# Transposes of attention groups and normed rows by DMA, head 0 projected two tiles at a time, y fetched a tile ahead

## The chip, the cores and the metric

The kernel runs on the 8 cores of one Trainium2 chip as one program. The metric is the device time of the slowest core in microseconds (us). Each core has its own matrix engine (TensorE, PE in the rows; PEld is its weight load), vector engine (DVE), scalar engine (ACT), GpSimd (POOL) and sync engine (SP), and 16 DMA engines. Every engine takes its instructions in program order, and waits in front of an instruction until the semaphores that it names are reached. Transfers that cast float32 weights to bf16 are issued by POOL, all others by SP.

## The reference, cut to what matters

```python
x = x + layernorm(attn(layernorm(x)))      # x: [4, 2048, 2048]
x = x + layernorm(ffn(layernorm(x)))
# attn, 16 heads of 128 channels, causal:
attn = softmax(mask(q @ k.T / sqrt(128)));  av = attn @ v
gate = sigmoid(q @ gate_w.T + gate_b)       # per head, 128 x 128
out  = concat_heads(av * gate) @ o_w.T
# ffn, 5632 inner channels:
hdn = silu((t @ gate_w.T) * gate_s) * ((t @ up_w.T) * up_s)
out = (hdn @ down_w.T) * down_s
```

## The kernel before

Two cores share one of the four batch entries, in tiles of 128 rows. The even core (`RoleA`) owns query tiles 0 to 8 and needs key tiles 0 to 8; the odd core (`RoleB`) owns query tiles 9 to 15 and needs all 16 key tiles. Tile names begin with `a_` or `b_` accordingly. All engines' instruction streams are written out by one Python pass, so the order of the code is the order on each engine.

**Prologue** (`prologue`, L810). For each row tile `t`: SP loads 1 MB of `x` (`load_x`), DVE takes the statistics (`x_stats`), ACT writes the normed tile as bf16 (`scale`, L425), PE transposes it in 16 blocks of 128x128 into PSUM (`back`, L433), and DVE and ACT copy one half each to `h1T`. Between the transposes of two tiles PE gets projection work of head 0: one tile of V of the heads 0 and 1 (`gen_v`, two tiles behind), and then matmuls of K and Q (`gen_k`, `gen_q`) from the generator `work`, as far as the counter `debt` allows. K and Q go in groups of `KGROUPS` and `GROUPS`: three tiles on the even cores, four (and for Q four and three) on the odd ones; a group is taken up only once its last tile is there. Weights come by casting transfers, started when a certain tile of `x` has landed (`weights`).

**Attention** (`attention`, L765). Per head, units of four 128x128 score blocks: 12 on an even core, 23 on an odd one. PE computes the scores, DVE adds a bias (L638), ACT takes the exponential (L645), and two units later PE multiplies with V (`values`). In between PE works off the projections of the next head (`fillers`). When the last key of a group of up to three query tiles is done, `close` (L674) divides by the row sums (DVE, L684 and L685, into `avn`). A small job, at the earliest three calls of `pop_small` later (two calls a unit), then transposes the group's tiles on PE into PSUM bank 5 (L693) and multiplies by the gate into `gat` (DVE, L698). Small jobs stand in one list, first in, first out. There are two `avn` buffers; where the job before the previous one is still outstanding, `close` runs small jobs at once.

**Output projection** (`out_proj`, L904). Per own tile 64 matmuls of 512 columns; `o_norm` (L944) normalizes, adds `x` (`load_xb`), stores the row sum `y2` to DRAM (`spill`), and ACT writes the second norm to `h2b`. `h2_turn` (L979) transposes it on PE in 16 blocks through two PSUM banks, copied by DVE and ACT into `h2T`: tile 0 in the middle of tile 2's matmuls, the others after the matmuls of the next tile but the last, which is transposed inside the feed-forward.

**Feed-forward and end.** `ffn` and `down` (six column blocks) are matmuls on `h2T` and `hdn`. `last_pass` (L1164) computes the last 512 columns tile by tile, takes the row statistics, loads `y2` back into the place of the tile's `hdn` (`load_y`, after the tile's matmuls) and finishes the tile before in `finish` (L1211: ACT, DVE, store). The last tile's matmuls run as two halves of 256 columns, and its `finish` has four pieces of 512.

Of the kernel before, what the change touches and what calls it, by code (L numbers as in the profile page):

```python
# [8 lines left out]
F32 = mybir.dt.float32  # L9
BF16 = mybir.dt.bfloat16  # L10
ALU = mybir.AluOpType
# [39 lines left out]
class Queues:  # L51
# [37 lines left out]
    def dma(self, chan, dst, src, waits=()):  # L89
# [7 lines left out]
        self.put(chan[0], lambda e: e.dma_start(dst, src), w, lane, 16)  # L97
        return out
# [14 lines left out]
class RoleA:  # L113
# [21 lines left out]
    P_AT, AVN_AT, ABSQ_AT = 175104, 181248, 182784  # L135
# [5 lines left out]
class RoleB:  # L141
# [19 lines left out]
    P_AT, AVN_AT, ABSQ_AT = 181248, 187392, 105472  # L161
# [9 lines left out]
class Prog:  # L171


    def __init__(self, nc, dram, psum, const, sems, role, tag):
        self.nc = nc
        self.d = dram
        self.ps = psum
        self.k = const
        self.q = Queues(sems)
        self.r = role  # L180
        self.tag = tag
        self.NT = role.NQ * 128
# [10 lines left out]
        self.o_done = range(14)  # L193
        self.small, self.now, self.rested, self.n_close = [], 0, 0, 0
        self.ring, self.ring_at = [4, 5, 6, 7], 0
# [7 lines left out]
    def memory(self):  # L203
# [23 lines left out]
                  for i in range(PRING)]  # L227
        self.avn = [sb(f"avn{i}", [128, 3, 128], BF16, r.AVN_AT + 768 * i)
                    for i in range(2)]
        self.absq = sb("absq", [128, NT], BF16, r.ABSQ_AT)  # L230
# [16 lines left out]
                  for i, a in enumerate(r.F_AT)]  # L247
        self.yb = [sb(f"yb{i}", [128, D], F32, r.HDN + HROW * 2 * i)
                   for i in range(r.NQ - 1)]
        self.yb.append(self.yb[0])  # L250
# [239 lines left out]
    def gen_k(self, h, c):  # L490
        t0, n = self.r.KGROUPS[c]
# [7 lines left out]
    def gen_q(self, h, c):  # L499
        a, n = self.r.GROUPS[c]  # L500
        yield from self.proj("q", h, self.r.Q0 + a, n, self.qT[h % 2], 128 * a)
# [26 lines left out]
    def gen_max(self, h):  # L528

        km, nk = self.k["km"][h % 2], len(self.r.KGROUPS)  # L530
# [143 lines left out]
    def close(self, h, b, x, n, t):  # L674
# [6 lines left out]
        while k >= 2 and k - 2 not in self.avn_tr:  # L681
            self.small.pop(0)[3]()
# [7 lines left out]

        def job():
# [4 lines left out]
            c = slice(128 * x, 128 * (x + n))  # L696
            th, src = self.th[h % 2], self.bank(5, 64 * n).bitcast(BF16)
# [4 lines left out]
            self.gat_tok[h] = tg  # L702
# [107 lines left out]
    def prologue(self):  # L810
# [20 lines left out]

        def chain():
            gens = [(a + n - 1, 0, c) for c, (a, n) in enumerate(r.KGROUPS)]
            gens += [(r.Q0 + a + n - 1, 1, c)
                     for c, (a, n) in enumerate(r.GROUPS)]
            for last, kind, c in sorted(gens):
                g = (self.gen_q if kind else self.gen_k)(0, c)
# [7 lines left out]
        debt = 0  # L845
        weights(0)
# [5 lines left out]
        for t in range(r.NK):  # L852
# [18 lines left out]
            for x in self.gen_v(0, t - 2, 1) if t > 1 else ():  # L871
                pass
# [5 lines left out]
            debt = min(debt + per, per)  # L878
# [8 lines left out]
        for x in self.gen_v(0, r.NK - 2, 1):  # L887
            pass
        for g in [self.gen_max(0)] + [self.gen_abs(0, c) for c in range(ng)]:
            for x in g:  # L890
                pass
# [12 lines left out]
    def out_proj(self):  # L904
# [7 lines left out]
        for t in range(r.NQ):  # L912
# [7 lines left out]
            for n, (kc, c) in enumerate(order):  # L920
                if t == 2 and n == 2 * KC:
                    self.h2_turn(0, 4)
# [130 lines left out]
    def ffn(self):  # L1053
# [17 lines left out]
        self.tok["o_rest"] = [self.h2_tr[r.NQ - 1], *self.spill.values()]  # L1071
# [88 lines left out]
    def load_y(self, t, waits):  # L1160
        self.y_in[t] = self.q.dma("Y", self.yb[t][:, :], self.d["y2"][t],
                                  [self.spill[t]] + waits)

    def last_pass(self, bank0):  # L1164
# [3 lines left out]
        for t in range(r.NQ):  # L1168
# [16 lines left out]
            if t == 1:  # L1185
                self.load_y(r.NQ - 1, self.out[0])
# [22 lines left out]
        self.finish(r.NQ - 1, tp, [512, 512, 512, 512])  # L1209

    def finish(self, t, t2, pieces):  # L1211

        q = self.q
        mv, yb, f = self.k["mv"][t % 4], self.yb[t], self.f[t % 2]
# [45 lines left out]
def constants(nc):  # L1260
# [23 lines left out]
    k["km"] = [sb(f"km{i}", [128, 8], F32) for i in range(2)]  # L1284
# [129 lines left out]
```

How the kernel before makes its waits and increments, by code:

```python
    def replay(self, eng, e, first, end):  # L104
        for wl, fn, sub, amt in self.ops[eng][first:end]:
            for s, v in wl:
                e.wait_ge(s.sem, v)
            ins = fn(e)
            if sub is not None:
                ins.then_inc(sub.sem, amt)
```

## Time and profile before

| | before |
|---|---|
| median of 3 runs | 1708.99 us (1708.89 to 1710.48) |
| the profiled execution, its own time | 1707.6 us |
| its span, slowest core (core 7, odd) | 1705.8 us |
| spans of the even cores 0, 2, 4, 6 | 1703.7, 1704.7, 1703.3, 1703.3 us |
| spans of the odd cores 1, 3, 5, 7 | 1703.3, 1705.7, 1704.8, 1705.8 us |
| PE busy on core 7 | 1653.5 us (97%) |
| DVE, ACT, POOL busy | 657.6 (39%), 459.9 (27%), 127.5 us (7%) |

The span runs from the first to the last instruction of a core; the own time of that execution is 1.8 us more. The slowest of eight cores sets the time, so an edit counts only by what it does to the slower of the two roles.

### The profile page before, as it was taken

The page shows a single profiled execution, that of the slowest core. Times are in us where ns is not written, and L with a number is a line of the kernel's source. Part 1 is how long each engine was busy: PE and PEld are TensorE (multiplying, and loading weights), DVE is VectorE, ACT ScalarE, POOL GpSimd, SP SyncE. Part 2 cuts the span into 40 slices and gives each one's busy share as a digit, 9 for nine tenths or more (in the row PEclk, how much of TensorE's full clock was granted, in tenths as well). Part 3 has the DMA queues.
Part 4 walks back from the last instruction along what each step waited for, and adds up shares of the span by engine and source line. Part 5 has one row for each costly group of instructions (what it writes and reads, how often), then busy time and mean ns, then how long its engine had stood idle before and what let it go on. Part 6 is the DMA issues. An engine that isn't in the chain of part 4 may idle for free.

```text
span 1705.8 us, 29447 instructions; the slowest of 8 cores (1703.3 to 1705.8 us)
## 1 busy us (share of the span) xinstructions
PE 1653.5 (97%) x11631; PEld 1053.4 (62%) x11631; DVE 657.6 (39%) x1406; ACT 459.9 (27%) x724; POOL 127.5 (7%) x245
## 2 busy tenths in 40 slices
PE   3899999999999999999999999999999999999997
PEld 2656666666666666665445555555555557888854
DVE  5946565655655656562662111111111110121135
ACT  3744444444444444444222111111111110000012
POOL 0000000000000000000000000000000021111100
PEclk9999999999999999999999999999999999999999
DMA  9832222222131313034338544454545477555557
GB/s 240 242 56 51 51 38 51 38 39 50 26 63 26 63 26 51 1 62 112 148 125 153 87 87 87 87 92 82 94 80 91 82 126 123 91 93 90 91 142 232
DMA packets 44065, 152.13 MB, mean 89 GB/s; under 512 B 5136, under 2 KB 6288, under 8 KB 39312
## 3 DMA queue, kind: packets, MB, share of 16 engines
q0 software_dynamic: 34704, 102.81, 35.5%
q1 hardware_dynamic: 9216, 47.33, 8.5%
q8 instruction: 98, 1.61, 0.4%
q14 instruction: 47, 0.39, 0.1%
HBM read 238.24 MB, written 14.68 MB: 148 GB/s over the span
## 4 chain that ended last, share of the span: by engine, by line
PE 91%; DVE 4%; issue 2%; DMA 1%; ACT 1%; DVEq 0%; ACTq 0%; SPq 0%
PE psum L359 91%; DVE st L389 2%; DMA xin<-x_l 1%; PE psum L364 1%; DMA b_yb<-y_d 0%; DVE psum L638 0%; DVE b_xb L956 0%; ACT mv L372 0%; DVE mv L391 0%; ACT b_h1b L425 0%; DVEq L1338 0%; DVE b_yb L1225 0%; DVE mv L376 0%; ACT b_yb L1219 0%; ACT b_h1T L453 0%
## 5 line engine op out<-in xcount | busy, mean ns | idle before, releaser
L359 PE MATMUL psum<-b_h2T,b_fw 128*128 128x384 bf16 (+1 forms) x2752 | 521.1, 352 | 0.0
L359 PEld LDWEIGHTS psum<-b_h2T,b_fw 128*128 128x128 bf16 x2752 | 269.2, 98 | 251.1
L359 PE MATMUL psum<-b_h1T,b_wb 128*128 128x512 bf16 (+1 forms) x1536 | 387.1, 370 | 0.4 <-DVE b_Bb L557 0.4
L645 ACT ACTIVATE b_P<-psum 128x512 bf16<-128x512 f32 (+1 forms) x368 | 217.9, 592 | 382.6 <-DVE psum L638 312.1
L638 DVE TENSOR_TENSOR psum<-psum,b_Bb 128x512 f32<-128x512 f32 (+2 forms) x480 | 236.3, 511 | 133.0 <-PE psum L359 130.2
L359 PE MATMUL psum<-b_wb,b_h1T 128*128 128x256 bf16 x2048 | 271.2, 274 | 0.0
L359 PE MATMUL psum<-b_wd,b_hdn 128*128 128x256 bf16 (+1 forms) x2200 | 268.5, 285 | 0.0
L359 PEld LDWEIGHTS psum<-b_wd,b_hdn 128*128 128x128 bf16 x2200 | 215.3, 98 | 53.2
L1046 DVE SCALAR_TENSOR_TENSOR b_hdn<-psum,cf,b_sg 128x512 bf16<-128x512 f32 (+1 forms) x88 | 60.2, 684 | 463.3 <-PE psum L359 462.0
L359 PEld LDWEIGHTS psum<-b_wb,b_h1T 128*128 128x128 bf16 x2048 | 193.6, 98 | 28.9
L359 PEld LDWEIGHTS psum<-b_h1T,b_wb 128*128 128x128 bf16 x1536 | 141.2, 98 | 105.1 <-issue 0.8
L1037 ACT ACTIVATE b_sg<-psum,cf 128x512 bf16<-128x512 f32 (+1 forms) x88 | 55.8, 634 | 460.9 <-PE psum L359 460.9
L359 PEld LDWEIGHTS psum<-b_V,b_P 128*128 128x128 bf16 x1456 | 112.4, 98 | 55.3 <-issue 0.5
L359 PE MATMUL psum<-b_V,b_P 128*128 128x129 bf16 x1456 | 142.5, 220 | 0.2
L359 PE MATMUL psum<-b_qT,b_kT 128*128 128x512 bf16 (+3 forms) x544 | 140.3, 308 | 0.9 <-ACT b_P L645 0.7
L1149 DVE TENSOR_TENSOR b_ffo<-psum,ds 128x512 f32<-128x512 f32 (+1 forms) x24 | 14.7, 611 | 174.1 <-PE psum L359 174.1
L495 DVE TENSOR_REDUCE km<-b_kT 128x1 f32<-128x512 bf16 x64 | 43.9, 686 | 89.1 <-ACT b_kT L482 89.1
L359 PEld LDWEIGHTS psum<-b_qT,b_kT 128*128 128x128 bf16 x544 | 53.2, 98 | 36.3 <-issue 2.7
L97 POOL DMA_DIRECT2D b_fw<-wg_d x43 | 22.8, 530 | 492.0 <-PE psum L359 372.1
L372 ACT ACT_TABLE_LOAD x1 | 1.3, 1283 | 215.5 <-DVE mv L1200 215.5
L364 PE MATMUL psum<-cb,b_h1b 128*128 128x128 bf16 x256 | 19.4, 236 | 38.1 <-ACT b_h1b L425 30.2
L359 PE MATMUL psum<-b_wo,b_gat 128*128 128x512 bf16 x224 | 54.3, 379 | 0.3 <-ACT b_qT L482 0.3
(84 smaller groups left out, 856.4 us busy)
## 6 DMA issues: line engine op xcount, KB each, us to landing
b_fw<-wg_d POOLq DMA_DIRECT2D x43, 512.0 KB, 5.3
b_fw<-wu_d POOLq DMA_DIRECT2D x43, 512.0 KB, 6.1
b_wd<-wd_d POOLq DMA_DIRECT2D x66, 256.0 KB, 3.7
xin<-x_l SPq DMA_DIRECT2D x15, 1024.0 KB, 7.8
b_wb<-wv_d POOLq DMA_DIRECT2D x16, 512.0 KB, 7.2
b_wb<-wk_d POOLq DMA_DIRECT2D x16, 512.0 KB, 5.9
b_wb<-wq_d POOLq DMA_DIRECT2D x16, 512.0 KB, 5.2
b_xb<-x_l SPq DMA_DIRECT2D x7, 1024.0 KB, 5.3
```

Source lines behind the costliest of these rows:

```text
L97: self.put(chan[0], lambda e: e.dma_start(dst, src), w, lane, 16)
L359: return self.q.do("T", lambda e: e.matmul(out, lhsT, rhs, start=start, stop=stop, skip_group_check=True), waits, tok)
L364: return self.q.do("T", lambda e: e.transpose(out, src, self.k["idn"][:, :]), waits, tok)
L372: return self.q.do("S", lambda e: e.activation(mv[:, 3:4], mv[:, 1:2], ACT.Sqrt, bias=self.k["eps"]), waits)
L389: t = q.do("V", (lambda i=i, ap=ap: lambda e: e.bn_stats(st[:, 6 * i:6 * i + 6], ap))(), w)
L495: self.tok["km", h] = self.q.do("V", lambda e: e.reduce_max(km[:, 1 + c:2 + c], dst[:, 128 * t0:128 * (t0 + n)], AXX, apply_absolute_value ...
L638: e.tensor_tensor(s, s, src[:, 128 * x:128 * y], ALU.add))(),
L645: te = self.q.do("S", lambda e: e.activation(p[:, 0:128 * n], self.bank(b, 128 * n), ACT.Exp, scale=CSC), [ta, self.av_tok.get(gi - PRING)])
L1037: ts = q.do("S", lambda e: e.activation(sg[:, 0:w], self.bank(out[0], w), ACT.Silu, scale=self.k["gs"][:, i:i + 1]), [tk[0], self.sg_free. ...
L1046: tv = q.do("V", lambda e: e.scalar_tensor_tensor(self.hdn[:, a:a + n, i, :], v(self.bank(out[1], w)), self.k["us"][:, i:i + 1], v(sg[:, 0 ...
L1149: ev = q.do("V", lambda e: e.tensor_tensor(self.ffo[:, 2 * p:2 * p + n, dc, :], self.bank(b, 256 * n).rearrange("p (t c) -> p t c", c=256) ...
```

## The change

- The row-group jobs of heads 0 to 12 no longer use PE: after `avn` is written, SP issues a transposing DMA from `avn` to a new buffer `avT` (two of them); the gate multiply on DVE reads `avT` and is due seven calls of `pop_small` after the close, no longer three. Heads 13 to 15 stay on PE.
- All own tiles but the last: the normed rows `h2b` go to `h2T` by one transposing DMA of 512 KB on SP's queue, issued in `o_norm` between the spill and the next load of `x`. Their `h2_turn` on PE, with its two copies, is gone.
- Head 0's K and Q go in groups of two tiles; `debt` may rise to one and a half shares; from tile `mid` on (7 on even cores, 8 on odd ones) V is one tile behind and not two.
- `yb` has three buffers in the places of tiles 0 to 2 of `hdn`; from tile 3 on `y2` is loaded one tile ahead, when the tile three before has been stored.
- The last `finish` has five pieces (256, 256, 512, 512, 512).

```diff
+    def dma(self, chan, dst, src, waits=(), turn=False):
...
+        self.put(chan[0], (lambda e: e.dma_start_transpose(dst, src)) if turn
+                 else (lambda e: e.dma_start(dst, src)), w, lane, 16)
...
     def close(self, h, b, x, n, t):
...
-        while k >= 2 and k - 2 not in self.avn_tr:
+        while k >= 2 and k - 2 not in self.avt_free:
             self.small.pop(0)[3]()
...
+        if h < H - 3:
+            self.avn_tr[k] = q.dma("Y", avT[:, 0:n, :],
+                                   avn[:, 0:n, :].rearrange("p t c -> p (t c)"),
+                                   [ev, self.avt_free.get(k - 2)], turn=True)
+
+            def job():
+                tg = q.do("V", lambda e: e.scalar_tensor_tensor(
...
+                    avT[:, 0:n, :], ALU.add, ALU.mult),
+                    [self.avn_tr[k], self.tok["th", h]])
+                self.avt_free[k] = self.gat_tok[h] = tg
+            self.small.append(("v", h, self.now + 7, job))
+            return
...
     def prologue(self):
...
+        kg = [(t, min(2, r.NK - t)) for t in range(0, r.NK, 2)]
+        qg = [(t, min(2, r.NQ - t)) for t in range(0, r.NQ, 2)]
...
+            gens = [(a + n - 1, 0, c) for c, (a, n) in enumerate(kg)]
+            gens += [(r.Q0 + a + n - 1, 1, c) for c, (a, n) in enumerate(qg)]
...
+        mid = r.NK - 2 if r.Q0 == 0 else r.NK // 2
...
-            for x in self.gen_v(0, t - 2, 1) if t > 1 else ():
-                pass
+            for v in ([] if t < 2 else [t - 2] if t < mid else
+                      [t - 2, t - 1] if t == mid else [t - 1]):
+                for x in self.gen_v(0, v, 1):
+                    pass
...
-            debt = min(debt + per, per)
+            debt = min(debt + per, 3 * per // 2)
...
     def out_proj(self):
...
-                if t == 2 and n == 2 * KC:
-                    self.h2_turn(0, 4)
...
-            if t > 1:
-                self.h2_turn(t - 1, 4 * ((t - 1) % 2))
             self.o_norm(t, sb, done)
...
         self.spill[t] = q.dma("Y", self.d["y2"][t], xb[:, :], [ty])
+        if t < r.NQ - 1:
+            tr = q.dma("Y", self.h2T[:, :, 128 * t:128 * t + 128], h2[:, :],
+                       [th], turn=True)
+            self.h2_tr[t] = self.h2_ev[t, 0] = self.h2_ev[t, 1] = tr
         if t + 2 < r.NQ:
             self.load_xb(t + 2, [self.spill[t], th])
...
     def last_pass(self, bank0):
...
-            if t < r.NQ - 1:
+            if t < 3:
                 self.load_y(t, [tk])
+            if 3 <= t + 1 < r.NQ:
+                self.load_y(t + 1, self.out[t - 2])
...
-        self.finish(r.NQ - 1, tp, [512, 512, 512, 512])
+        self.finish(r.NQ - 1, tp, [256, 256, 512, 512, 512])
```

## Rows read from the trace of the kernel before

**Rows 1.** Core 2, prologue and attention: PE, PEld, DVE, ACT, POOL, clock, DMA share, GB/s.
```profile
0.00:72.00 72.00, 44.99 (x386) 34.08 (x386) 38.86 (x91) 35.37 (x40) 6.15 (x15) 1.00 0.86 201
72.00:555.00 483.00, 480.71 (x3851) 336.68 (x3851) 277.95 (x703) 199.24 (x379) 29.58 (x56) 1.00 0.37 69
```

**Rows 2.** The chain that ended last on core 7: start, us, what.
```profile
833.08 0.89 PE psum L364 x16
833.97 13.81 PE psum L359 x64
...
907.51 777.61 PE psum L359 x4864
```

**Rows 3.** Groups by line and form, PE, core 6: busy, mean ns, idle before.
```profile
L364 PE MATMUL psum<-cb,a_avn 128*128 128x128 bf16 x144 | 15.8, 219 | 2.0 <-DVE a_Bb L557 2.0
...
L364 PE MATMUL psum<-cb,a_h2b 128*128 128x128 bf16 x144 | 9.5, 219 | 0.9 <-DVE a_xb L956 0.9
```

**Rows 4.** DMA issues by line, core 7: KB each, median us to landing.
```profile
b_wb<-wq_d POOLq DMA_DIRECT2D x16, 512.0 KB, 5.2
...
y_d<-b_xb SPq DMA_DIRECT2D x7, 1024.0 KB, 4.8
...
ds<-ds_d SPq DMA_DIRECT2D x8, 128.0 KB, 3.1
```

**Rows 5.** Head 0's Q weights on core 0, K weights on core 7: us to landing.
```profile
a_wb<-wq_d POOLq DMA_DIRECT2D x1, 512.0 KB, 22.6
...
b_wb<-wk_d POOLq DMA_DIRECT2D x1, 512.0 KB, 16.8
```

**Rows 6.** Core 7, DVE in order of time, first and third close of a head.
```profile
420.76 0.56 DVE L685 TENSOR_TENSOR b_avn<-psum,rc 128x384 bf16<-128x384 f32 x1
...
427.40 0.16 DVE L684 RECIPROCAL rc<-psum 128x1 f32<-128x1 f32 x1
```

**Rows 7.** Core 0 (even), PE in order of time, prologue.
```profile
29.66 1.22 PE L364 MATMUL psum<-cb,a_h1b 128*128 128x128 bf16 x16
...
33.23 1.95 PE L359 MATMUL psum<-a_h1T,a_wb 128*128 128x384 bf16 x11 [0.61 <-DMA a_wb<-wk_d]
...
39.19 1.14 PE L359 MATMUL psum<-a_h1T,a_wb 128*128 128x384 bf16 x6 [0.55 <-DMA a_wb<-wq_d]
...
56.48 1.05 PE L364 MATMUL psum<-cb,a_h1b 128*128 128x128 bf16 x16 [0.78 <-ACT a_h1b L425]
...
65.94 3.66 PE L359 MATMUL psum<-a_wb,a_h1T 128*128 128x256 bf16 x32
69.44 0.75 PE L359 MATMUL psum<-a_absq,cb 128*128 128x384 bf16 x2
```

**Rows 8.** Core 0, ACT in order of time, one tile of the prologue.
```profile
42.99 1.01 ACT L453 COPY a_h1T<-psum 128x1024 bf16<-128x1024 bf16 x1
43.90 2.10 ACT L425 ACTIVATE a_h1b<-xin,mv 128x2048 bf16<-128x2048 f32 x1
```

**Rows 9.** Core 7 (odd), PE in order of time, prologue.
```profile
35.91 1.18 PE L364 MATMUL psum<-cb,b_h1b 128*128 128x128 bf16 x16
...
91.55 1.05 PE L364 MATMUL psum<-cb,b_h1b 128*128 128x128 bf16 x16 [1.74 <-ACT b_h1b L425]
...
106.78 0.83 PE L359 MATMUL psum<-b_absq,cb 128*128 128x512 bf16 x2
```

**Rows 10.** Core 7, POOL: issue of head 0's K weights.
```profile
21.52 0.53 POOL L97 DMA_DIRECT2D b_wb<-wk_d  x1 [2.80 <-DMA xin<-x_l]
```

**Rows 11.** Core 7, the end: PE's last run, evacuation of the last half.
```profile
1639.83 54.88 PE L359 MATMUL psum<-b_wd,b_hdn 128*128 128x512 bf16 x297
...
1696.62 0.41 DVE L1190 TENSOR_TENSOR b_f<-psum,ds 128x256 f32<-128x256 f32 x1
```

**Rows 12.** Core 6, the end, the same two rows.
```profile
1639.66 50.99 PE L359 MATMUL psum<-a_wd,a_hdn 128*128 128x512 bf16 x275
...
1691.99 0.41 DVE L1190 TENSOR_TENSOR a_f<-psum,ds 128x256 f32<-128x256 f32 x1
```

More of the change, by code:

```diff
@@ L87, in do @@
         return out
-    def dma(self, chan, dst, src, waits=()):
+    def dma(self, chan, dst, src, waits=(), turn=False):
         lane = self.lanes[chan][self.turn[chan]]
@@ L134 @@
     F_AT = [160768, 162816]
-    P_AT, AVN_AT, ABSQ_AT = 175104, 181248, 182784
+    P_AT, AVN_AT, ABSQ_AT, AVT_AT = 175104, 181248, 182784, 185088
     H1B = 36864
@@ L160 @@
     F_AT = [181248, 183296]
-    P_AT, AVN_AT, ABSQ_AT = 181248, 187392, 105472
+    P_AT, AVN_AT, ABSQ_AT, AVT_AT = 181248, 187392, 105472, 188928
     H1B = 107520
@@ L193, in __init__ @@
         self.o_done = range(14)
+        self.avt_free = {}
         self.small, self.now, self.rested, self.n_close = [], 0, 0, 0
@@ L229, in memory @@
                     for i in range(2)]
+        self.avT = [sb(f"avT{i}", [128, 3, 128], BF16, r.AVT_AT + 768 * i)
+                    for i in range(2)]
         self.absq = sb("absq", [128, NT], BF16, r.ABSQ_AT)
@@ L248, in memory @@
         self.yb = [sb(f"yb{i}", [128, D], F32, r.HDN + HROW * 2 * i)
-                   for i in range(r.NQ - 1)]
-        self.yb.append(self.yb[0])
+                   for i in range(3)]
     def bank(self, b, n=512):
@@ L488, in proj, with gen_k @@
         yield n * 128
-    def gen_k(self, h, c):
-        t0, n = self.r.KGROUPS[c]
+    def gen_k(self, h, c, groups=None):
+        t0, n = (groups or self.r.KGROUPS)[c]
         dst = self.kT[h % 2]
@@ L497, in gen_k, with gen_q @@
             apply_absolute_value=True), [self.tok["k_ev", h]])
-    def gen_q(self, h, c):
-        a, n = self.r.GROUPS[c]
+    def gen_q(self, h, c, groups=None):
+        a, n = (groups or self.r.GROUPS)[c]
         yield from self.proj("q", h, self.r.Q0 + a, n, self.qT[h % 2], 128 * a)
@@ L526, in gen_v, with gen_max @@
         yield 256
-    def gen_max(self, h):
-        km, nk = self.k["km"][h % 2], len(self.r.KGROUPS)
+    def gen_max(self, h, nk=None):
+        km, nk = self.k["km"][h % 2], nk or len(self.r.KGROUPS)
         self.tok["kmax", h] = self.q.do("V", lambda e: e.reduce_max(
@@ L689, in close @@
         self.bf[b] = [ev]
+        c = slice(128 * x, 128 * (x + n))
+        th, avT = self.th[h % 2], self.avT[k % 2]
+        if h < H - 3:
[4 more added lines that the diff above has]
+                tg = q.do("V", lambda e: e.scalar_tensor_tensor(
+                    self.gat[:, h, c].rearrange("p (t c) -> p t c", c=128),
+                    th[:, c].rearrange("p (t c) -> p t c", c=128), 1.0,
+                    avT[:, 0:n, :], ALU.add, ALU.mult),
[3 more added lines that the diff above has]
+            return
         def job():
@@ L695, in job @@
             self.avn_tr[k] = t
-            c = slice(128 * x, 128 * (x + n))
-            th, src = self.th[h % 2], self.bank(5, 64 * n).bitcast(BF16)
+            src = self.bank(5, 64 * n).bitcast(BF16)
             tg = q.do("V", lambda e: e.scalar_tensor_tensor(
@@ L701, in job @@
             self.bf[5] = [tg]
-            self.gat_tok[h] = tg
+            self.avt_free[k] = self.gat_tok[h] = tg
         self.small.append(("t", h, self.now + 3, job))
@@ L830, in weights @@
                     self.cast([self.x_in[t]])
+        kg = [(t, min(2, r.NK - t)) for t in range(0, r.NK, 2)]
+        qg = [(t, min(2, r.NQ - t)) for t in range(0, r.NQ, 2)]
         def chain():
-            gens = [(a + n - 1, 0, c) for c, (a, n) in enumerate(r.KGROUPS)]
-            gens += [(r.Q0 + a + n - 1, 1, c)
-                     for c, (a, n) in enumerate(r.GROUPS)]
+            gens = [(a + n - 1, 0, c) for c, (a, n) in enumerate(kg)]
+            gens += [(r.Q0 + a + n - 1, 1, c) for c, (a, n) in enumerate(qg)]
             for last, kind, c in sorted(gens):
-                g = (self.gen_q if kind else self.gen_k)(0, c)
+                g = self.gen_q(0, c, qg) if kind else self.gen_k(0, c, kg)
                 while self.seen_tile < last:
@@ L886, in prologue @@
             pass
-        for x in self.gen_v(0, r.NK - 2, 1):
-            pass
-        for g in [self.gen_max(0)] + [self.gen_abs(0, c) for c in range(ng)]:
+        for g in [self.gen_max(0, len(kg))] + [self.gen_abs(0, c) for c in range(ng)]:
             for x in g:
@@ L919, in out_proj @@
             done = {}
-            for n, (kc, c) in enumerate(order):
-                if t == 2 and n == 2 * KC:
-                    self.h2_turn(0, 4)
+            for kc, c in order:
                 if t == 0 and c == 0:
@@ L1070, in ffn @@
             self.ffn_act(i, g, ready)
-        self.tok["o_rest"] = [self.h2_tr[r.NQ - 1], *self.spill.values()]
+        self.tok["o_rest"] = [*self.h2_tr.values(), *self.spill.values()]
         self.ring, self.ring_at = [0, 1, 2, 3, 4, 5, 6, 7], 2 * ni
@@ L1160, in load_y @@
     def load_y(self, t, waits):
-        self.y_in[t] = self.q.dma("Y", self.yb[t][:, :], self.d["y2"][t],
+        self.y_in[t] = self.q.dma("Y", self.yb[t % 3][:, :], self.d["y2"][t],
                                   [self.spill[t]] + waits)
@@ L1283, in constants @@
     k["m3"] = [sb(f"m3{i}", [128, 8], F32) for i in range(2)]
-    k["km"] = [sb(f"km{i}", [128, 8], F32) for i in range(2)]
+    k["km"] = [sb(f"km{i}", [128, 16], F32) for i in range(2)]
     k["rc"] = [sb(f"rc{i}", [128, 4], F32) for i in range(2)]
```

5 lines of the change are left out of this document (1 added, 4 removed).

## The prediction, made before the changed kernel had run

> **What bounds the kernel now.** I read the spans of the cores first (the table above): even and odd cores end within 2.5 us of each other, the slowest of each, 2 and 7, within 1.1. So the new time is that of whichever role gains less, and both must be worked out. The stretches came next: on core 2 PE is busy for 480.71 of 483 us of attention [rows 1], and in the output projection the chain of waits is PE behind PE without a gap, 0.89 us of transposes and 13.81 us of matmuls a tile [rows 2]. There a microsecond taken off PE is a microsecond of the span, unless another engine takes its place. The prologue is another stage: 44.99 of 72 us of PE, with the DMA engines at 0.86 [rows 1]; PE waits for rows and weights, and work taken off it is worth nothing by itself. What it waits for is read from its timeline below, where it is needed, and so is the end, where a load, ACT and DVE follow each other behind the matmuls.
>
> **One transpose.** The group by line gives a mean of 219 ns [rows 3], but that holds the latency of a pipelined instruction. Sixteen in a row take 0.89 us on the chain [rows 2], 56 ns each. This is the price I use.
>
> **Attention groups.** Removed on an even core: 9 tiles x 13 heads = 117 transposes, 6.6 us; on an odd one 7 x 13 = 91, 5.1 us. The even cores' jobs also waited 2.0 us for PSUM bank 5, held by another copy [rows 3]; 13/16 of it is 1.6 us. (I count nothing of the kind on odd cores.) Added: 39 DMAs on SP, which has nothing else to issue during attention, and DVE's gate multiply waits for them. The operation isn't in the trace. Lower bound of its landing: 3.1 us, the 128 KB row on the same queue [rows 4]. Upper bound: 22.6 us, a transfer in the saturated prologue [rows 5]. In attention the DMA share is 0.37 [rows 1] and even a 512 KB weight transfer lands in 5.2 us [rows 4]; I take 3 to 5 us for 96 KB. What covers it on the odd cores, which are tighter: the first group's `avn` ends at 421.32, and the third close, three units or six calls later, at 427.40 [rows 6], forces its multiply, 6.1 us behind; the others are due after seven such calls. So at 3 to 5 us the wait costs nothing. If the DMA lands later, the multiply blocks DVE; behind it stand the bias adds (L638), behind them the exponentials, and PE's `values` two units later: the stall reaches PE once that lag is used up.
>
> **The second norm.** Removed: 128 transposes on an even core (7.2 us), 96 on an odd one (5.4 us), and the one wait of 0.9 us of PE for a PSUM bank held by `o_norm` [rows 3], which odd cores have too, as the code is the same. DVE and ACT lose their copies, off the path. Added: one 512 KB DMA a tile between the spill and the load of `x`. Landing: at least 3.1 us (128 KB) [rows 4], at most 22.6 us (512 KB in the saturated stage) [rows 5]; nearest is the 1 MB spill in this very stage, 4.8 us [rows 4], and I take 5. A tile lasts 13.8 us after the change and the loads behind it run two tiles ahead, so it is hidden.
>
> For this price the Trainium skill has two answers, neither of which the trace of before can show. Advanced Engine Details and Errata, X-Bar Transpose (TRN2), says that transposing DMAs are as fast as plain ones; by that the sum stands. VectorE: DVE Perf Modes, The three transpose paths, gives 1309 ns for 128x128 by DMA against 390 ns by TensorE; if blocks follow one another, an estimate from that page is 3.9 us of data for a group and 20.9 us for a tile, and the sum would be that of rival (b).
>
> **Head 0, even cores.** K's and Q's first groups now need tiles 0 and 1 alone, so they stand in PE's queue in step 2, behind V's first tile and ahead of the transposes of tile 3, which began at 29.66 [rows 7]. Their weights aren't there: on core 0 PE, then coming up with later work, still waited for K's until 33.23 and for Q's until 39.19 [rows 7]. By the column counter (6144 columns: 16 matmuls of K, 8 of Q, of 256 columns, 0.11 us each by V's 32 in 3.50 us [rows 7]) PE now waits until 33.2, works to 35.0, waits until 39.2, works to 40.1. Only then come the transposes of tile 3. From tile to tile it then takes 0.9 (transposes) + 1.0 + 2.1 (ACT's copy and scaling [rows 8]) + 0.2 = 4.2 us, or, where the counter lets PE do more, 0.9 + 1.75 (V) + 24 x 0.11 = 5.3. Tiles 4 to 8 begin at 44.3, 49.6, 54.1 (ACT has K's copy too), 59.4 and 64.7, against 56.48 for the last before [rows 7]. Behind it less is left: 0.9 + 1.75 + 3.5 + 1.8 (the single tile of K and Q) + 1.75 = 9.7 us, to 74.4, against 69.44 [rows 7]: 5.0 us lost. Bounds: 3.5 (Q lands 1.5 us earlier, since the last load of `x` starts later) to 7 (single tiles of K and Q at twice the price).
>
> **Head 0, odd cores.** Only K stands early: V's first tile ends at 35.9 [rows 9], K's weights land at 21.52 + 16.8 = 38.3 [rows 5, 10]. Tile 3 is transposed at 40.1, not 35.91 [rows 9]. The same stepping (4.3 us a tile, 4.4 with a K group, 6.2 at tile 8 with two V tiles) brings tile 15 to 95.1, against 91.55; but behind it stand 48 matmuls of K and Q, one tile of Q and two of V, with its transposes 10.6 us, where 15.2 stood before [rows 9]. The row sums begin at 105.7, not 106.78: 1.1 us won. Bounds: 2 lost to 4 won.
>
> **y a tile ahead.** The last but one tile's `y2` is loaded after its own matmuls, so its ACT and DVE work holds DVE when the last matmuls end at 1694.71; their evacuation comes at 1696.62 [rows 11]. With `y2` there before, DVE is free: 1.9 us. Even: 1690.65 against 1691.99, 1.3 us [rows 12]. Five pieces for four: one more instruction on ACT and DVE, the first started earlier; I take 0, at most 0.4 us (the short DVE row [rows 11]) either way.
>
> **Sum.** Even: 6.6 + 1.6 + 7.2 + 0.9 + 1.3 - 5.0 = 12.6 us won, 1704.7 - 12.6 = 1692.1. Odd: 5.1 + 5.4 + 0.9 + 1.9 + 1.1 = 14.4 us, 1705.8 - 14.4 = 1691.4. The even cores become the slowest, and the span falls by 13.7 us. The profiled execution's 1707.6 becomes 1693.9; the median of the runs is 1.4 us above that execution, so 1695.3 us.
>
> **Rivals.** (a) *The head-0 regrouping eats much of it.* The waits for weights stand in the rows; what speaks against a larger loss is that tile loads go on during the stall. With 7 us lost on even cores and landings late enough to cost 0.1 us a close (39 closes, 4 us), the even cores win 6.6 us: about 1702. (b) *Slower: the 512 KB transposes back up SP's queue.* If they run one after another, six of them begin at about 820 on an odd core (a tile before 833.08), and the second feed-forward group needs the last at about 928 (907.51 [rows 2] plus 96 matmuls of 0.216). At the upper bound, 22.6 us each, the last lands at 956: a stall of 28 us against 14.4 won, 1709 + 13.6 = about 1723 us. The sign turns where one takes 20 us alone, or some 10 us if the spill and the load of every tile (4.8 us each [rows 4]) stand in line with it. For: size and queue. Against: plain transfers of twice the size land in 5 us in this stage. (c) *No change:* DVE's waits in attention give back what PE won. That needs 13 us over 39 closes, 0.33 us of PE each, thus landings beyond about 8 us (6 covered, some 2 of lag). A DMA share of 0.37 speaks against it, queueing behind a weight transfer for it. About 1708. (d) *More:* weights land earlier and the odd cores' prologue wins 4 us: about 1690.
>
> **Chances.** Forecast (1691 to 1699) 0.57; (a) 0.20; (b) 0.11; (c) 0.07; (d) 0.05. A measurement of this kernel can tell about 0.2% (3.4 us) from no change; so faster 0.82, same 0.07, slower 0.11. Range: 1689 (just under d) to 1706, which takes in (a) and its worse half; outside are (b), most of (c) and a little below, under 0.2.
>
> **What the profile after would show.** PE transposes of `avn` down to 27 (even) and 21 (odd), of `h2b` to 16. Transposing DMAs on SP's queue: 96 KB landing in 3 to 5 us, 512 KB in about 5; gate multiplies with no idle of DVE before them. On even cores PE waiting for Q's weights behind K, some 4 us, and tile 3's transposes at about 40; first row sums 5 us later; on odd cores 1 us earlier. The last evacuation right behind the last matmul. Wrong would make it: landings above 6 us in attention or 10 us in the output projection, loads of `x` or of weights that slow down beside the transposes, or a prologue whose weights land at other times than before.

## The result: 1703.5 us, a gain of 5.8 us where 13.7 were forecast

| | before | after |
|---|---|---|
| median of the runs | 1709.3 us | 1703.5 us (1698.0 to 1707.9, 7 runs) |
| ratio, 95% interval | | 0.9967 (0.9951 to 0.9983) |
| profiled execution, its own time | 1707.6 us | 1707.9 us |
| span by core, 0 to 7 | 1703.3 to 1705.8 us | 1695.0, 1701.4, 1698.1, 1706.4, 1694.1, 1699.4, 1695.5, 1694.7 us |

Faster by 0.33%, inside the range of 1689 to 1706, with less than half of the forecast gain. The profiled execution is the slowest of the seven, so I read its stages core by core and keep its total apart. Runs in which cores of one die (0 to 3 or 4 to 7) were granted a lower clock for long are left out of the ratios, and of the times given below for two experiments, K's weights requested earlier and `y` ahead with five pieces. Which core ends last has changed: in all seven runs an odd core, where the forecast had the even ones. In the mean over four cores the even spans fell by 8.1 us (forecast 12.6), the odd ones by 4.4 (forecast 14.4).

The table cuts the spans at four places in PE's order of time: the first row sum (`absq`), the first matmuls of the output projection behind the last one with V, the first of the feed-forward stage, and the last of all. Each number is what the stage got shorter by, mean of four cores, beside the forecast's term.

| won, us | even: forecast | even: measured | odd: forecast | odd: measured |
|---|---|---|---|---|
| up to the first row sum | -5.0 | -6.3 | +1.1 | **-3.4** |
| attention | 8.2 | 9.2 | 5.1 | **1.9** |
| output projection | 8.1 | 7.8 | 6.3 | 6.4 |
| feed-forward stage | 0 | 0 | 0 | -1.4 |
| PE's end to the end of the span | 1.3 | **-2.7** | 1.9 | 0.9 |
| sum | 12.6 | 8.1 | 14.4 | 4.4 |

**Where it went as forecast.** The output projection first. In the chain of waits on core 7 (start, us, what; answers to [rows 2]) and in core 6's groups by line and form (answers to [rows 3]):

```profile
892.97 3.61 PE psum L363 x16
896.58 0.89 PE psum L368 x16
897.47 787.22 PE psum L363 x4952
```

```profile
L368 PE MATMUL psum<-cb,a_avn 128*128 128x128 bf16 x27 | 3.0, 219 | 0.2 <-DVE a_Bb L561 0.2
...
L368 PE MATMUL psum<-cb,a_h2b 128*128 128x128 bf16 x16 | 1.1, 219 | 0.0
```

The 144 and 144 transposes have become 27 and 16, their waits for banks 2.0 and 0.9 us have become 0.2 and 0.0, and in front of the feed-forward stage stands only the last tile's 0.89 us. The DMAs that took their place, by line on core 7 (KB each, median us from issue to landing; answers to [rows 4]):

```profile
b_avT<-b_avn SPq DMA_TRANSPOSE x39, 2.4
...
b_h2T<-b_h2b SPq DMA_TRANSPOSE x6, 4.3
```

2.4 us for 96 KB and 4.3 us for 512 KB in the median: below the 3 to 5 and the 5 us that I took (the slowest groups took far longer, see below). The Trainium skill's Advanced Engine Details and Errata, X-Bar Transpose (TRN2), says that transposing DMAs are as fast as plain ones. In time to landing the trace agrees (a plain 512 KB of weights takes 5.2 us, a plain spill of 1 MB 4.8 us [rows 4]); per byte it doesn't, as the spill moves twice as much in about the same time. The Trainium skill's VectorE: DVE Perf Modes, The three transpose paths, has 1309 ns for a 128x128 block; sixteen blocks in 4.3 us are 0.27 us each here, and the measurement decides.

Rival (b), the backed-up queue, falls with these landings, and (c), no change, with the time.

**The start of the odd cores.** PE in order of time on core 3, which ends last (start, us, engine, line, operation, count, and in brackets the idle time before it and what ended it; answers to [rows 9]):

```profile
27.35 1.86 PE L368 MATMUL psum<-cb,b_h1b 128*128 128x128 bf16 x16 [3.35 <-ACT b_h1b L429]
33.37 3.57 PE L363 MATMUL psum<-b_wb,b_h1T 128*128 128x256 bf16 x16 [4.16 <-DMA b_wb<-wv_d]
40.68 3.57 PE L363 MATMUL psum<-b_h1T,b_wb 128*128 128x256 bf16 x16 [3.74 <-DMA b_wb<-wk_d]
44.05 1.35 PE L368 MATMUL psum<-cb,b_h1b 128*128 128x128 bf16 x16
...
99.76 1.05 PE L368 MATMUL psum<-cb,b_h1b 128*128 128x128 bf16 x16 [1.62 <-ACT b_h1b L429]
...
102.39 6.30 PE L363 MATMUL psum<-b_h1T,b_wb 128*128 128x256 bf16 x64
...
110.27 0.62 PE L363 MATMUL psum<-b_absq,cb 128*128 128x512 bf16 x2
```

V's first tile waits 4.16 us for its weights, then K's first group stands in the queue and PE sits for 3.74 us until K's weights have landed. The group of 16 matmuls runs in 3.57 us, twice what 16 matmuls of 256 columns take later on (1.91). The transposes of tile 3 stand behind it, at 44.05, and every tile after them is late, since each needs the one before. Tile 15 comes at 99.76, the row sums at 110.27. The same core before, its transposes of tiles 3 and 15 and its row sums:

```profile
32.76 1.05 PE L364 MATMUL psum<-cb,b_h1b 128*128 128x128 bf16 x16 [0.88 <-DVE b_V L520]
...
90.58 1.05 PE L364 MATMUL psum<-cb,b_h1b 128*128 128x128 bf16 x16 [1.67 <-ACT b_h1b L425]
...
105.81 0.83 PE L359 MATMUL psum<-b_absq,cb 128*128 128x512 bf16 x2
```

**The late landing in attention.** The gate multiply was to find its transposes landed. DVE in order of time on core 5, one of the longest such waits (3.82 us on core 1 is the longest), and PE at the same place:

```profile
654.55 1.59 DVE L642 TENSOR_TENSOR psum<-psum,b_Bb 128x256 f32<-128x256 f32 x3
659.81 0.56 DVE L703 SCALAR_TENSOR_TENSOR b_gat<-b_th,b_avT 128x384 bf16<-128x384 bf16 x1 [3.67 <-DMA b_avT<-b_avn]
660.28 0.68 DVE L499 TENSOR_REDUCE km<-b_kT 128x1 f32<-128x512 bf16 x1
```

```profile
660.17 0.81 PE L363 MATMUL psum<-b_h1T,b_wb 128*128 128x512 bf16 x3
662.47 0.38 PE L363 MATMUL psum<-b_qT,b_kT 128*128 128x512 bf16 x1 [1.49 <-ACT b_P L649]
```

DVE stands for 3.67 us, the exponential behind it comes late, and 1.49 us of that reach PE. POOL had issued two 512 KB loads of `wo` weights from 647.87 on, at the same head boundary; the group's transposing DMA, issued at 651.3, landed after 8.5 us. The slowest group of each odd core landed after 6.5 to 8.6 us, each issued 3 to 4 us behind two such loads. Such collisions are few: 4 to 6 waits of DVE on each odd core, none on an even one. PE waits 0.7 to 3.0 us an odd core for late exponentials, where it was 0.7 before.

### The profile page after: what moved, and what is told of

The parts are those of the page before. It is cut to its first block, busy times and chain, and to the rows that moved or that the text cites. A ratio compares the mean times of both kernels' runs of the same rounds, so it can differ in the third digit from the quotient of the medians.

```text
span 1706.4 us, 29381 instructions; the slowest of 8 cores (1694.1 to 1706.4 us)
## 1 busy us (share of the span) xinstructions
PE 1649.5 (97%) x11540; PEld 1054.6 (62%) x11540; DVE 654.2 (38%) x1405; ACT 454.5 (27%) x725; POOL 127.5 (7%) x245
## 4 chain that ended last, share of the span: by engine, by line
PE 90%; DMA 4%; DVE 3%; issue 1%; ACT 1%; SPq 0%; DVEq 0%; POOL 0%; ACTq 0%; POOLq 0%
PE psum L363 90%; DVE st L393 1%; DMA b_wb<-wk_d 1%; DMA b_fw<-wu_d 1%; DMA xin<-x_l 1%; DMA y_d<-b_yb 1%; PE psum L368 0%; DMA b_avT<-b_avn 0%; DMA b_yb<-y_d 0%; DVE psum L642 0%; ACT b_h1b L429 0%; DVE b_h1T L453 0%; DVE b_yb L1248 0%; SPq L99 0%; ACT b_yb L1242 0%
## 5 line engine op out<-in xcount | busy, mean ns | idle before, releaser
L363 PE MATMUL psum<-b_h1T,b_wb 128*128 128x512 bf16 (+3 forms) x1632 | 391.2, 361 | 4.3 <-DMA b_wb<-wk_d 3.7
L363 PEld LDWEIGHTS psum<-b_h1T,b_wb 128*128 128x128 bf16 x1632 | 151.1, 98 | 107.0 <-issue 8.9
L363 PEld LDWEIGHTS psum<-b_qT,b_kT 128*128 128x128 bf16 x544 | 53.3, 98 | 38.9 <-issue 5.5
L499 DVE TENSOR_REDUCE km<-b_kT 128x1 f32<-128x512 bf16 (+1 forms) x68 | 44.4, 654 | 84.8 <-ACT b_kT L486 84.8
L524 DVE CAST b_V<-psum 128x512 bf16<-128x512 f32 (+1 forms) x72 | 44.6, 620 | 36.3 <-PE psum L363 36.2
L363 PE MATMUL psum<-b_wb,b_gat 128*128 128x512 bf16 x224 | 54.5, 379 | 0.0
```

The costliest lines, as they stand in the source:

```text
L363: return self.q.do("T", lambda e: e.matmul(out, lhsT, rhs, start=start, stop=stop, skip_group_check=True), waits, tok)
L499: self.tok["km", h] = self.q.do("V", lambda e: e.reduce_max(km[:, 1 + c:2 + c], dst[:, 128 * t0:128 * (t0 + n)], AXX, apply_absolute_value ...
L524: ev = self.q.do("V", lambda e: e.tensor_copy(dst, src), [t, free, self.ones_tok])
```

## The experiments

Theory A: the shortfall of 8 us lies in head 0, whose projections are taken up before their weights are there. Theory B: it lies in attention, where DVE waits for landings that collide with weight loads. Theory C: in the profiled execution the granted clock falls to 0.81 for 4 to 5 us at a time, on cores 0 to 3 at 145 and 568 us, on cores 2 and 3 also at 211, 227, 391 and 503 us, and the crossbar (the transposing DMAs) does that. For scale, core 3's attention takes 5.8 us longer than core 7's; the stretches below 1, taken at their shortfall, add up to 5.1 us (1.8 on core 1), and PE's extra waits to 1.0.

The kernel before, run beside each set of experiments, took 1708.9 to 1709.2 us; ratios are to it, with a 95% interval.

### Head 0 as before, all else changed

```diff
-            gens = [(a + n - 1, 0, c) for c, (a, n) in enumerate(kg)]
-            gens += [(r.Q0 + a + n - 1, 1, c) for c, (a, n) in enumerate(qg)]
+            gens = [(a + n - 1, 0, c) for c, (a, n) in enumerate(r.KGROUPS)]
+            gens += [(r.Q0 + a + n - 1, 1, c)
+                     for c, (a, n) in enumerate(r.GROUPS)]
...
-            debt = min(debt + per, 3 * per // 2)
+            debt = min(debt + per, per)
```

with the old order of V tiles.

> The changed kernel with head 0's K and Q in their old groups, the old counter and the old order of V (the prologue of the kernel before); crossbar and y as changed. Theory A (most of the shortfall of 8 us lies in head 0): the first row sums come 6 to 7 us earlier on even cores and 4 to 7 earlier on odd ones, and the time falls from 1703.5 to about 1697 (1694 to 1700). Theory B (most of it lies in attention, where gate multiplies wait for late crossbar landings): the slowest odd cores win under 2 us, 1701.5 or more.

Measured: 1698.0 us, ratio 0.9933 (0.9920 to 0.9946). The first row sums came at 70.5 to 72.8 us on even cores (76.2 to 78.1 with the regrouping) and at 104.3 to 106.9 on odd ones (106.2 to 110.9). So 5.5 of the missing 8 us lie in head 0; A, not B, is the larger part. DVE's waits for the crossbar stayed (4.0 to 9.0 us an odd core), which B would have made decisive.

### The new groups, but held until their weights are there

```diff
-                while self.seen_tile < last:
+                while self.seen_tile < max(last, 3):
```

> The changed kernel, with the chain of head 0's K and Q not taken up before tile 4's step, so that no projection stands in PE's queue before its weights have landed. Theory A: tile 3's transposes begin at about 33 to 36 us on odd cores, not 40 to 44, and at about 30 on even ones; the first row sums come 4 to 7 us earlier on both roles, and the time is about 1698. Rival: the work left over behind the last tile grows by what the wait gives back, the row sums come within 2 us of where they are, and the time stays at 1702 to 1704.

Measured: 1695.8 us (1694.7 to 1697.3), ratio 0.9925 (0.9912 to 0.9938). Within the noise it is the fastest version here, and within 0.5 us of the forecast of 1695.3. That closeness is in part luck: in its profile the spans are 16.1 us (even) and 15.0 (odd) shorter than before in the mean, where the forecast had 12.6 and 14.4. PE in order of time on core 3:

```profile
25.97 1.86 PE L368 MATMUL psum<-cb,b_h1b 128*128 128x128 bf16 x16 [3.35 <-ACT b_h1b L429]
29.94 3.57 PE L363 MATMUL psum<-b_wb,b_h1T 128*128 128x256 bf16 x16 [2.11 <-DMA b_wb<-wv_d]
33.31 1.40 PE L368 MATMUL psum<-cb,b_h1b 128*128 128x128 bf16 x16
...
40.70 2.13 PE L363 MATMUL psum<-b_h1T,b_wb 128*128 128x256 bf16 x18
...
90.06 1.05 PE L368 MATMUL psum<-cb,b_h1b 128*128 128x128 bf16 x16 [1.61 <-ACT b_h1b L429]
...
92.69 6.30 PE L363 MATMUL psum<-b_h1T,b_wb 128*128 128x256 bf16 x64
...
100.57 0.62 PE L363 MATMUL psum<-b_absq,cb 128*128 128x512 bf16 x2
```

Tile 3's transposes come right behind V's first tile, at 33.31. K comes up at 40.70, with no wait, and 18 matmuls take 2.13 us. What is left for the end is what it was, 64 matmuls in 6.30 us, so nothing was put off by the hold: the counter catches up in the steps between, where PE had been waiting for ACT. Row sums 99.2 to 103.8 us on odd cores, 69.8 to 72.4 on even ones. The rival, a longer remainder, falls.

### The crossbar of the heads taken back

```diff
-        if h < H - 3:
+        if h < 0:
```

> The changed kernel with all groups of heads transposed by TensorE again; the second norm's transposes by DMA, head 0 and y as changed. Theory A: attention takes 461 to 463 us on even and 688.5 on odd cores again, that is 8 to 10 and 5 us more, so about 1708. Theory B: the late landings had eaten the gain on cores 1, 3 and 5, so these stay where they are, core 7 alone gets 5 us slower, and the time is 1703 to 1705, with the odd cores within 3 us of each other. A third theory (C: the granted clock falls in attention because of the crossbar's transfers): no stretch below 0.98 from 100 to 750 us on cores 0 to 3; if it is something else of the change, such stretches stay.

Measured: 1705.7 us, ratio 0.9981 (0.9972 to 0.9990). Attention took 688.7 us on odd cores and 459.8 on even ones (means), as A said for the odd ones and 1 to 3 us less than it said for the even ones, but the time rose by 2.1 us and not by 4.5: with early head 0, odd cores keep only 1.9 us of the crossbar's 5.1, and an even core ends last now in ten of the eleven runs that count. By itself that decides nothing between A and B. For C, there is no fall of the clock between 100 and 750 us. But neither is there one on these cores in five other runs that kept the crossbar in the heads (head 0 as before, held, three buffers, held with three buffers, held with the second norm on TensorE), so the crossbar alone doesn't bring the falls. They do come back in the changed kernel: in three of its six other runs the mean granted clock of cores 1 and 3 is 0.993 to 0.995, where it is 0.996 or more in every run that counts of the other versions named so far. And 0.81 was granted without any crossbar, on cores 0 and 1 from 100 to 200 us of a run of the kernel before with the regrouping and K's weights requested earlier (below). What brings the falls stays open. In the run with the median time, 1703.5 us, cores 1 and 3 read 0.996 and 0.997.

The same edit on top of the held chain:

> The chain held, and all groups of heads transposed by TensorE again: the price of the crossbar in attention when head 0 no longer hides it. By the forecast's term (5.1 us on odd cores, 8.2 on even ones): attention 688.5 on odd and 460 to 462 on even cores, the odd cores set the end, 1695.8 + 4.6 = 1700.4 us. Rival (the late landings give most of it back on the slowest core, as the small difference of 2.1 us with the unheld chain suggests): 1698 or less.

Measured: 1700.2 us, ratio 0.9950 (0.9936 to 0.9964); attention 688.9 and 459.8 us. By stage that is 4.8 us above the held chain on odd cores, where the forecast's term says 5.1, and 9.5 on even ones, where it says 8.2: with head 0 mended the odd cores' term holds, and the even cores' was rather too small. That the time is 4.4 us above, near the odd cores' term, is a coincidence: the odd cores end last in all five runs of the held chain, the even ones in all five that count here.

### Three buffers, the multiply later

```diff
-        rc, avn = self.k["rc"][k % 2], self.avn[k % 2]
-        while k >= 2 and k - 2 not in self.avt_free:
+        rc, avn = self.k["rc"][k % 2], self.avn[k % 3]
+        while k >= 3 and k - 3 not in self.avt_free:
...
-            self.small.append(("v", h, self.now + 7, job))
+            self.small.append(("v", h, self.now + 10, job))
```

with a third `avn` and `avT`.

> The changed kernel with three buffers each for the groups and their transposes in place of two, and a gate multiply due ten calls after its close, not seven: a landing may come some 10 us after the close before anything waits. Theory B: DVE's wait for the crossbar falls from 6 to 9 us an odd core to under 1, the odd cores' attention from 683.6 to 689.4 us to 684 on all four, and the time by 3 us or more, to 1700.5 or less. Theory A: the waits were covered, at most 1 us. Theory C: cores 1 and 3 stay 2 to 4 us behind cores 5 and 7.

Measured: 1702.3 us, ratio 0.9962 (0.9949 to 0.9975). DVE no longer waits for the crossbar on any odd core. Waits on core 5 between 100 and 760 us (engine, line, what it waited for: us, times, longest), first after the change, then here, where the row of the gate multiply is missing and PE's waits are back at the 0.7 us of a core without stalls:

```profile
DVE b_gat L703 <- DMA b_avT<-b_avn: 8.8, 4, 3.7
...
PE psum L363 <- ACT b_P L649: 2.7, 3, 1.5
```

```profile
PE psum L367 <- ACT b_P L653: 0.7, 2, 0.4
```

Attention and output projection together take 774.8 us on all four odd cores, against 774.5 to 780.3 with two buffers. The odd cores' mean is 2.6 us less, but 1.7 of that are the falls of the clock on cores 1 and 3, which this execution doesn't have. B's mechanism is there and worth about 0.9 us; the time fell by 1.2 us, not by 3. Together with the hold:

> The chain of head 0 held as in the run before and the three buffers with the later gate multiply, together. Theory A + B: attention and output projection take 774.3 us on all odd cores (683.4 + 90.9, the undisturbed sum), 1 to 2 us less than the held chain's slower cores, and the time falls from 1695.8 to about 1694.5. Theory A alone: the landings' stalls that are left (PE waited 0.7 to 2.0 us an odd core) are not what ends last; 1695 to 1696.5.

Measured: 1696.0 us, ratio 0.9922 (0.9908 to 0.9936): no difference from the held chain. There, two buffers already came to 775.0 us for attention and output projection in the mean of the odd cores, the same as three. B is a small part of the shortfall.

### The second norm's tiles back on TensorE, chain held

The loop over the output projection, and the norm behind it, as before.

> The chain held, and the second norm's tiles transposed by TensorE again, crossbar in the heads kept. By the forecast's term (6.3 us on odd, 8.1 on even cores): the output projection takes 97.3 us on odd and 125 to 127 on even cores, and the time is 1695.8 + 6.4 = 1702.2. Rival: part of it is given back in the feed-forward stage, where the transfers or loads come late; then 1698 to 1700.

Measured: 1703.4 us, ratio 0.9967 (0.9954 to 0.9980), with 97.3 us on odd and 126.9 on even cores for the output projection, 6.4 and 8.2 us more than in the held chain. 7.6 us where 6.4 were expected: the terms hold in full, and it is the even cores, with the larger one, that end last in all six runs.

### The regrouping alone, in the kernel before

> The kernel before with the regrouped head 0 alone: K and Q two tiles at a time, the counter of 3/2, V in its new order; no crossbar, y as before. Theory A: the projections stand in PE's queue before their weights whatever else is changed, so the first row sums come 6 to 7 us later on even and 4 to 7 on odd cores, and the time rises from 1709.2 to about 1714.5 (1713 to 1717). Rival: the loss arises only together with the crossbar's transfers or another part; then 1708 to 1711.

Measured: 1712.7 us, ratio 1.0024 (1.0014 to 1.0034), slower. Row sums at 75.0 to 76.4 us (even) and 108.7 to 109.9 (odd). The loss needs none of the other parts. With the full hold, as in the diff above, and no crossbar:

> The kernel before with the regrouped head 0, its chain held until tile 4's step; no crossbar. Theory A: what the regrouping alone lost (1709 to 1712.7) comes back by the hold alone, without any other part of the change: first row sums at 69 to 73 us on even cores, as before, and at 99 to 104 on odd ones, not 109 to 110; even cores then end last and the time is 1707.5 to 1709.5. Rival (the two-tile groups themselves cost something): 1710.5 or more.

Measured: 1707.4 us, ratio 0.9988 (0.9978 to 0.9997). Row sums at 69.4 to 74.9 and 100.8 to 104.4 us. The hold alone gives 5.4 us back, so the groups of two and their copies cost nothing that shows. With a hold until tile 3's step, `max(last, 2)`:

> A smaller dose: the same kernel with the chain held until tile 3's step. K's first group on odd cores (weights landing at 37 to 40 us) and Q's on even ones still stand in the queue early, behind tile 3's transposes. Theory A: PE waits 1 to 3 us there, row sums 1 to 3 us later than with the full hold, time 1709 to 1711. Rival (any hold does it): as the full hold, within 1 us.

Measured: 1708.9 us, ratio 0.9998 (0.9989 to 1.0008). Less hold, less won: on core 2 PE waits 4.3 us for Q's weights, on core 1 1.0 us for K's. The time lies between the two forecasts, 1.5 us above the full hold and just under theory A's 1709; the dose goes A's way, at the edge of what these runs tell apart.

The weights themselves, without a hold:

```diff
-                       (("k", 0), r.Q0 and 3 or 1), (("q", 0), r.Q0 and 8 or 2),
+                       (("k", 0), r.Q0 and 2 or 1), (("q", 0), r.Q0 and 8 or 2),
```

> The kernel before with the regrouped head 0, chain not held, and K's weights on odd cores requested right behind V's, one tile of x earlier. Theory A: they land 2 to 3 us earlier, PE's wait for them shrinks by as much, and odd cores' row sums come at 106 to 108 us, not 109 to 110; even cores stay at 75 to 76 and hold the time at 1711 to 1713. Rival (the DMA engines are full, so rows of x lose what K gains): odd row sums at 109 to 110.

Measured: 1712.2 us (seven runs, 1711.5 to 1714.2), ratio 1.002, as with the regrouping alone. Core 7 still waited 2.8 us for K's weights and core 5 2.1 (2.7 and 2.4 with the regrouping alone), and core 7's row sums came at 109.7 us: the rival, no gain. The dose was small: on cores 3, 5 and 7 the weights were requested 0.6 to 1.5 us earlier, and landed at 39.0 to 42.5 us, not at 38.9 to 39.9. So asking this much earlier didn't bring them earlier; that the loads of `x` keep the DMA engines full there (a share of 0.86 on core 2 [rows 1]) fits, but was not tested by itself. Taking the work up later does help.

### y a tile ahead

In the kernel before, the loads of `y` and the five pieces alone:

> The kernel before with y fetched a tile ahead and five pieces at the end, nothing else. By the forecast's term: from PE's end to DVE's last 6.3 us in place of 7.3 to 8.2, 1.3 us on even and 1.9 on odd cores, time 1707 to 1708. Rival (the last pieces wait for their stores anyway): no change, 1708.5 to 1709.5.

Measured: 1710.1 us (ten runs, 1708.6 to 1711.8), ratio 1.001: no gain, rather a loss, and an even core ends last in all ten. DVE's last instruction did come 6.3 to 6.4 us behind PE's on six of eight cores, as forecast; but on even cores the span ended 15.3 us (mean) behind PE, and not 13.3. Taking the two parts by themselves:

```diff
-        self.finish(r.NQ - 1, tp, [512, 512, 512, 512])
+        self.finish(r.NQ - 1, tp, [256, 256, 512, 512, 512])
```

> The kernel before with five pieces for four at the last tile, y fetched as before. Theory D (the late last load of y delays the last stores): nothing changes, 13 to 13.8 us from PE's end to the end of the span on even cores, time 1708.5 to 1709.5. Rival (the fifth store does it): 15 us on even cores and 1710 to 1711.

Measured: 1709.2 us, ratio 1.000 (0.999 to 1.001), 13.3 us on even cores. And `y` ahead with the old four pieces:

> The kernel before with y a tile ahead and the old four pieces. Theory D: even cores take 15 to 16 us from PE's end to the end of the span, as with both parts (15.3), odd ones 10.5; time 1709.5 to 1711. Rival (the fifth store does it): 12 to 13 us on even cores, 1.3 less than before, and 1707 to 1708.

Measured: 1710.5 us, ratio 1.0007 (0.9997 to 1.0016), 15.7 us on even cores, 10.8 on odd ones, and an even core ends last in all eleven runs that count. So the loads do it, not the fifth piece. The chain of waits on core 0 of this run ends so:

```profile
677.06 958.68 PE psum L358 x6636
...
1637.35 10.04 DMA y_d<-a_yb
...
1648.43 10.82 DMA y_d<-a_yb
...
1660.28 7.89 DMA y_d<-a_yb
...
1669.20 9.68 DMA y_d<-a_yb
...
1679.90 9.79 DMA y_d<-a_yb
1689.76 6.97 DMA a_yb<-y_d
```

Stores of `y` of 8 to 11 us and the load behind them, no longer PE's matmuls, set the end: with three buffers and a tile ahead, the load of tile t + 1 has to wait until tile t - 2 is stored. For the last tile the change makes the load later, not earlier: the kernel before loads its `y2` early (`if t == 1: self.load_y(r.NQ - 1, self.out[0])` in the old `last_pass`; on core 0 at 1632 us), here it is requested at 1690. It is so on core 4 too, and these two have the longest spans of the run, 1709.1 and 1710.3 us; on core 2, where the chain is PE's to the end, it is 1704.1. In the kernel before, the chain of the four even cores has the last load of `y` in it as well (that of the last tile but one), but PE up to there. On core 0 of this run DVE is done at 1700.4, and the span goes on to 1709.1. In the mean of even cores DVE's end to the end of the span is 8.9 us here, 9.6 after the change and 5.6 before. That stretch, the last stores behind DVE, stood in no term of mine. Why it grows is only half explained: on cores 2 and 6 of this run, where no load is late, it is 7.9 and 9.2 us too, and in the two versions with `y` ahead and all heads' groups on TensorE it is 6.0 and 6.8 us.

## Why the forecast was wrong, step by step

**Head 0, odd cores: the step that failed.** "1.1 us won" rests on two sizes, both read or taken for core 7 alone: K's weights land at 38.3 us, and the 16 matmuls behind the wait take 1.8. On core 7 the result came true (tile 3 at 40.1, tile 15 at 95.1, row sums at 105.7 us; measured 40.26, 95.69 and 106.20, 0.6 won), but by luck: the weights landed at 36.8, and the matmuls took 3.36, two errors of some 1.5 us that cancel. On cores 1, 3 and 5 K's weights landed at 39.4 to 40.5 us, the matmuls took 3.3 to 3.6, and tile 3 was transposed at 42.7 to 44.1. Besides, core 7 had started late in the trace of before, with its first transposes at 20.0 us, the other three at 16.8 to 17.7 and row sums at 104.0 to 105.8, so that on the other three less was to be won. So cores 1, 3 and 5 lost 6.9, 4.5 and 2.8 us, and the odd cores became the slowest. A look at the other cores' rows of before would not have been enough: on core 3 K's weights landed at 37.5 us then (issue at 18.0), at 40.4 after the change (issue at 21.2). Weights that land at other times than before stood among the forecast's signs of being wrong, but not in its sum. My bounds, 2 lost to 4 won, allowed for neither. The hold shows the rest of the step to be right, and more: with the wait gone, the two-tile groups and the shorter remainder win 4.0 us (row sums 105.6 to 101.6 us in the mean of odd cores; 101.6 to 102.6 in the five runs with the full hold).

**Head 0, even cores.** 5.0 lost, bounds 3.5 to 7: 6.3. The mechanism is as told; PE on core 0 in order of time (answers to [rows 7]):

```profile
33.35 3.17 PE L363 MATMUL psum<-a_h1T,a_wb 128*128 128x256 bf16 x16 [2.74 <-DMA a_wb<-wk_d]
39.69 1.87 PE L363 MATMUL psum<-a_h1T,a_wb 128*128 128x256 bf16 x8 [3.17 <-DMA a_wb<-wq_d]
41.36 1.75 PE L368 MATMUL psum<-cb,a_h1b 128*128 128x128 bf16 x16
...
66.73 1.06 PE L368 MATMUL psum<-cb,a_h1b 128*128 128x128 bf16 x16
...
76.40 0.49 PE L363 MATMUL psum<-a_absq,cb 128*128 128x384 bf16 x2
```

PE waits for K's weights until 33.35 and for Q's until 39.69 (forecast 33.2 and 39.2), and tile 3's transposes come at 41.36, not 40.1. Here too the first matmuls behind each wait are slow: 16 in 3.17 us, 8 in 1.87. The hold takes all but 0.9 us of it back (row sums at 71.4 in the mean, 70.5 before), and wins nothing beyond.

**Attention.** On even cores the term was too small: cores 4 and 6, without falls of the clock, won 10.4 us where 8.2 were forecast (0 and 2: 9.6 and 6.6). 9.5 of that are the crossbar's (459.8 us without it, 450.3 with it, chain held), and 0.8 came with the regrouping (460.7 to 459.8 us with it alone). On core 2 PE is busy in 472.54 of the 473 us (answers to [rows 1]):

```profile
72.00:545.00 473.00, 472.54 (x3754) 332.36 (x3753) 269.07 (x695) 198.16 (x383) 30.65 (x58) 0.99 0.42 78
```

On odd cores, core 7 won 4.9 of the 5.1; cores 1, 3 and 5 won 1.5, -0.9 and 2.2. I had taken the usual landing, 3 to 5 us, as enough below the 6.1 us of cover, where the slowest took up to 8.6, and counted the "queueing behind a weight transfer" only as something that speaks for rival (c). It happens at the head boundaries, where the first group of a head closes and POOL issues weights. Core 5's shortfall of 2.9 us is nearly all PE's waits for late exponentials (2.3 us more than core 7); on cores 1 and 3 these waits are 1.6 and 1.0 us more than on core 7, and the falls of the clock, whose cause is open, come on top with 1.8 and 5.1. In the mean of the odd cores the falls make 1.7 of the 3.2 us that are missing.

**Feed-forward.** Not in the sum, and 1.4 us lost on odd cores. PE waits 1.0 to 1.6 us there for weights of `wg` and `wu` on each odd core; before, no such wait. That a stage which starts earlier finds the next load less far along is my reading of the waits, and was not tested.

**The end.** Right to DVE's last instruction on even cores (1.3 won; on odd ones 1.2 of 1.9), wrong beyond it: 1.3 won on even cores became 2.7 lost, as the stores behind DVE were not counted. As the even cores don't end last, this cost the changed kernel little; in the kernel before, where all cores end together, it is all the change there is.

**The rivals.** It came out near (a) in its time, 1702, but mostly by luck: (a) has the even cores end last, with 7 us lost in head 0 and 4 by late landings. Of this the even cores' loss in head 0 is there (6.3 us), their landings cost nothing, and the odd cores end last, which stood in no rival. The output projection's 6.3 and 8.1 us, the odd cores' largest term and nearly that of the even ones, were right within 0.4.

## What to carry to other kernels

When a regrouping makes a projection ready earlier in an in-order queue, ask first whether its weights have landed: work that is taken up too early blocks what stands behind it, and holding it back by two steps was worth 7.7 us here, more than the change itself had won. Don't build on one landing time: four cores of one program differed by 3.7 us in the same landing, one core by 2.9 us from one run to the next, and the slowest sets the time. And follow the end beyond the last compute instruction: look for a load that a prefetch scheme makes later, and for the last stores.

## What the runs showed that I had not expected

After a wait for weights of some microseconds the first 16 matmuls of 256 columns took 3.2 to 3.6 us after the change (2.4 to 3.6 in other runs), later ones of 256 columns 1.9. On core 3 the granted clock of that stretch (40.7 to 44.0 us) reads 1.00, so the row of the clock doesn't name the reason. On core 7 (37.0 to 40.3 us, the same 16 matmuls in 3.36) it reads 0.53, close to 0.50, the lower of the clock's two levels (1.2 GHz), and on cores 0, 2 and 6 0.50 to 0.57 from 39 to 43 us, behind PE's waits for weights. A wait of 3.7 us for weights thus cost over 5.

A transposing DMA of 512 KB landed in 4.3 us in the output projection, as fast as a plain one of that size does elsewhere (5.2 us for 512 KB of weights [rows 4]); one of 96 KB in 2.4 us, and in up to 8.6 us behind two loads of 512 KB.
